# Cross-attention and mixture-of-experts layer on one core: zeroing, row loads, logits, gathers and sums put in another order

### What is the reference?

```python
def xattn(h, token_ids, Wg, Wu, Wd):            # all three are ctx, (4, 256, 256)
    expert_ids = min(clip(token_ids, 0, 12499) // 3125, 3)
    for e in range(4):
        y = (silu(h @ Wg[e].T) * (h @ Wu[e].T)) @ Wd[e].T
        out = where(expert_ids == e, y, out)
    return out

def ffn(x, sw1, sw2, sw3, ew1, ew2, ew3, wr):   # 8 experts, 2 chosen
    shared = (silu(x @ sw1.T) * (x @ sw3.T)) @ sw2.T
    top_p, top_i = top_k(softmax(x @ wr.T), 2)
    gates = sum(one_hot(top_i, 8) * (top_p / sum(top_p)), -2)
    eo = each expert: (silu(x @ ew1.T) * (x @ ew3.T)) @ ew2.T
    return shared + sum(eo * gates)

x = x + xattn(layernorm(x), ids, ctx, ctx, ctx)
x = x + ffn(layernorm(x), ...)
```

### Which lines change?

The work is the same, in another order and partly on other engines:

- `aux` is zeroed on VectorE instead of GpSimd, and the remainders of weight units 0 to 3 (`OWN`) are made on VectorE; before, only unit 0's was. SyncE's waits follow. GpSimd gathers the rows of x two per iteration.
- SyncE issues the loads of the first four `h2` tiles from iteration 8 on, ahead of the later weight units; units 12 to 14 come after the last store of `h2`.
- After the attention loop, the shared tiles 0 to 3 and the routing are written out one by one on each engine. The last logits, the choice and `rank` stand ahead of tile 2's products, not of tile 3's, and the last logits ahead of tile 1's. VectorE makes all 16 columns of `place2`.
- GpSimd starts gathers when `src` is known, ahead of two sums of shared tiles.
- ScalarE's Exp for the gates, and the Silu that brings its table back, stand ahead of the expert tiles instead of after tile k = 14.
- TensorE runs 12 small matmuls on constants ahead of the expert tiles.
- Two of the final sums stand one step earlier.

```diff
-EXP_AT = FIRST + 10
+OWN = 4
...
-                if n == NSTAGE:
-                    sp.wait_ge(s_dlo, 1)
-                elif NSTAGE < n < AHEAD + NSTAGE:
-                    sp.wait_ge(s_plo, n - NSTAGE)
-                elif n >= AHEAD + NSTAGE:
-                    sp.wait_ge(s_dlo, n - NSTAGE - AHEAD + 2)
+                j = n - NSTAGE
+                if 0 <= j < OWN:
+                    sp.wait_ge(s_dlo, j + 1)
+                elif OWN <= j < AHEAD:
+                    sp.wait_ge(s_plo, j - OWN + 1)
+                elif j >= AHEAD:
+                    sp.wait_ge(s_dlo, j - AHEAD + OWN + 1)
...
             for i in range(NS + 3):
-                if i + NSTAGE < AHEAD + NSTAGE:
+                if i + NSTAGE < AHEAD:
                     load_unit(i + NSTAGE)
                 if i >= 6:
                     store_h2(i - 6)
-                if 0 <= i - (NS + 3 - EARLY) < EARLY:
-                    load_rows(i - (NS + 3 - EARLY))
-            for n in range(AHEAD + NSTAGE, NU):
+                if 0 <= i - 8 < EARLY:
+                    load_rows(i - 8)
+            for n in range(AHEAD, NU):
                 load_unit(n)
...
             for i in range(-3, NS + 2):
                 scales(i)
-                if i == 0:
-                    pool.wait_ge(s_ctxlo, CE)
-                    pool.memset(aux[:, :], 0.0).then_inc(s_zero, 1)
-                for s in ((3, 4, 5) if i == -3 else (i + 8,)):
+                for s in (2 * i + 9, 2 * i + 10):
                     if s < NS:
                         gather_x(s)
-                if 1 <= i + 1 < AHEAD:
+                if OWN <= i + 1 < AHEAD:
                     low(i + 1)
...
-            pool.wait_ge(s_lof, 1)
-            for c in range(NPL):
-                pool.tensor_scalar(place2[:, c, :], iota[:, :], lof[:, c:c + 1], None,
-                                   ALU.is_equal).then_inc(s_place2p, 1)
-            for k in range(2, EARLY):
-                add_shared(k)
...
-            pool.wait_ge(s_slots, 2)
+            pool.wait_ge(s_slots, 1)
             for p in (0, 1):
                 pool.wait_ge(s_h2st[p], 16 * (TT // 2))
-            for k in range(FIRST - 3, NK):
-                if FIRST <= k + 3 < END:
-                    gather(k + 3)
+            for k in range(FIRST, FIRST + 3):
+                gather(k)
+            add_shared(2)
+            add_shared(3)
+            pool.wait_ge(s_slots, 2)
+            for k in range(FIRST + 1, NK):
+                if k + 2 < END and k + 2 >= FIRST + 3:
+                    gather(k + 2)
                 if not shared(k - 3):
                     put(k - 3)
...
-            for i in range(-2, NS + 3):
+            for i in range(-2, NS):
...
-                if i >= NS:
-                    ffn(i - NS - 1)
...
-            ffn(FIRST - 2)
-            silu2(FIRST - 1)
-            hidden_high(FIRST - 2)
-            take_shared(FIRST - 3)
-            hidden_high(FIRST - 1)
-            take_shared(FIRST - 2)
-            take_shared(FIRST - 1)
+            hidden_high1(NS - 1)
+            input_high(0)
+            norm2(NS - 3)
+            h2T_copy(NS - 3)
+            norm2(NS - 2)
+            silu2(0)
+            h2T_copy(NS - 2)
+            norm2(NS - 1)
+            input_high(1)
+            h2T_copy(NS - 1)
+            hidden_high(0)
+            silu2(1)
+            input_high(2)
+            take_shared(0)
+            hidden_high(1)
+            silu2(2)
+            input_high(3)
+            take_shared(1)
+            silu2(3)
+            hidden_high(2)
+            take_shared(2)
+            hidden_high(3)
+            take_shared(3)
+            act.wait_ge(s_lead, 1)
+            act.activation(expo[:, :], expo[:, :], ACT.Exp).then_inc(s_exp, 1)
+            act.activation(warm[:, :], part[:, :], ACT.Silu)
             for k in range(FIRST - 1, NK + 2):
                 ffn(k)
...
-                if k == EXP_AT:
-                    act.wait_ge(s_lead, 1)
-                    act.activation(expo[:, :], expo[:, :], ACT.Exp).then_inc(s_exp, 1)
-                    act.activation(warm[:, :], part[:, :], ACT.Silu)
...
-            for i in range(-3, NS + 5):
...
-                if i == 0:
-                    low(0)
+                if i == -1:
+                    dve.memset(aux[:, :], 0.0).then_inc(s_zero, 1)
+                if 0 <= i + 1 < OWN:
+                    low(i + 1)
...
             def place_onehots():
-                n = C - NPL
-                dve.tensor_tensor(place2[:, NPL:, :], lof[:, NPL:].unsqueeze(2).to_broadcast([P, n, P]),
-                                  iota[:, :].unsqueeze(1).to_broadcast([P, n, P]), ALU.is_equal).then_inc(s_place2, 1)
+                dve.tensor_tensor(place2, lof[:, :].unsqueeze(2).to_broadcast([P, C, P]),
+                                  iota[:, :].unsqueeze(1).to_broadcast([P, C, P]), ALU.is_equal).then_inc(s_place2, 1)
...
+            finish1(NS - 2)
+            hidden_low1(NS - 1)
+            stats_x2(NS - 2)
+            input_low(0)
+            aggregate2(NS - 2)
...
+            finish1(NS - 1)
+            order_logits(NS - 4)
+            stats_x2(NS - 1)
+            find_logits(NS - 4)
...
+            copy_logits(NS - 1)
+            order_logits(NS - 1)
+            find_logits(NS - 1)
             choose()
-            ffn(FIRST - 2)
+            gates()
+            hidden_low(0)
+            hidden(1)
             bases()
             find_slots()
-            hidden_low(FIRST - 2)
-            hidden(FIRST - 1)
+            input_low(2)
             places()
+            hidden_low(1)
             token_lists()
+            input_low(3)
             place_onehots()
-            hidden_low(FIRST - 1)
+            hidden(2)
             slots()
+            hidden_low(2)
+            hidden(3)
             tile_experts()
-            gates()
+            hidden_low(3)
             for k in range(FIRST - 1, NK + 2):
+                if k == NK:
+                    dve.wait_ge(s_gate, 1)
+                    finish(0)
+                    finish(1)
                 if k == NK + 1:
-                    dve.wait_ge(s_gate, 1)
-                    for r in range(EARLY):
-                        finish(r)
+                    finish(2)
+                    finish(3)
                 ffn(k)
                 if AHEAD <= AHEAD + k - FIRST < NU:
                     low(AHEAD + k - FIRST)
-                if k == EXP_AT + 1:
+                if k == FIRST + 1:
                     finish_gates()
...
-            for i in range(-1, NS + 4):
+            warm_up(16, ps_hid)
...
-                if NS <= i < NS + 3:
-                    ffn(i - NS - 1)
-            ffn(FIRST - 2, before_up=rank)
-            transpose_hid(FIRST - 2)
-            down(FIRST - 3)
-            transpose_hid(FIRST - 1)
-            down(FIRST - 2)
+            transpose_hid1(NS - 1)
+            rows_in(0)
+            logits(NS - 4)
+            transpose_h2(NS - 3)
+            attend_down(NS - 1)
+            up(0)
+            logits(NS - 3)
+            transpose_h2(NS - 2)
+            rows_in(1)
+            logits(NS - 2)
+            transpose_h2(NS - 1)
+            transpose_hid(0)
+            logits(NS - 1)
+            up(1)
+            rank()
+            rows_in(2)
+            down(0)
+            transpose_hid(1)
+            up(2)
+            rows_in(3)
+            down(1)
+            up(3)
             invert()
-            down(FIRST - 1)
+            transpose_hid(2)
+            down(2)
+            transpose_hid(3)
+            down(3)
+            warm_up(12, ps_in)
             for k in range(FIRST - 1, NK + 2):
                 ffn(k)
```

More of the change, by code:

```diff
@@ L38 @@
 NSTAGE = 3
-NPL = 2
 EPS = 1e-5
@@ L223, in build @@
         s_taken, s_rank, s_te = sem("taken"), sem("ranked"), sem("tile_experts")
-        s_lof, s_place2p, s_place2, s_tokens = sem("places_known"), sem("places_gpsimd"), sem("places"), sem("token_lists")
+        s_lof, s_place2, s_tokens = sem("places_known"), sem("places"), sem("token_lists")
         s_inv, s_slots = sem("slot_tokens_summed"), sem("slots_ready")
@@ L535, in ffn @@
             def ffn(k):
-                if 0 <= k < NK and k != FIRST - 1:
+                if FIRST <= k < NK:
                     silu2(k)
-                if 0 <= k + 1 < NK:
+                if k + 1 < NK:
                     input_high(k + 1)
-                if 0 <= k - 1 < NK and k - 1 not in (FIRST - 2, FIRST - 1):
+                if FIRST <= k - 1 < NK:
                     hidden_high(k - 1)
-                if k == FIRST - 2:
-                    take_shared(0)
                 if not shared(k - 2):
                     take_y(k - 2)
-            for i in range(-2, NS + 3):
+            for i in range(-2, NS):
                 if 0 <= i - 1 < NS:
@@ L764, in _ @@
             fix_tile = [dve.value_load(tb[0:1, b:b + 1], min_val=0, max_val=TT - 1) for b in range(NF)]
-            for i in range(-3, NS + 5):
```

(96 more changed lines are left out.)

### What did one profiled run look like?

How to read it: one execution, slowest core, us unless ns; L and a number is a source line. 1 busy time by engine, 2 the same in 40 slices (tenths; PEclk the granted TensorE clock), 3 DMA queues, 4 the chain that set the end, 5 groups by cost and what they waited for, 6 DMA issues and landing times.

```text
span 217.7 us, 3895 instructions
## 1 busy us (share of the span) xinstructions
PE 162.9 (75%) x1120; PEld 148.8 (68%) x1120; DVE 114.1 (52%) x329; ACT 97.7 (45%) x217; POOL 112.2 (52%) x154
## 2 busy tenths in 40 slices
PE   3315958888967883366999999979999999997100
PEld 3303847778957783355989899869998989996100
DVE  5772535767852479503747465466532425255930
ACT  3334626678742431014566565866535444432000
POOL 3378999787851014452175757636755232310770
PEclk9999975899999999559999999999999999999755
DMA  5822334454573000033356565632222321119420
GB/s 144 268 81 74 102 102 138 106 144 96 180 214 119 1 0 0 19 105 86 90 143 192 148 193 146 192 127 78 74 72 75 96 75 48 50 37 283 163 96 24
DMA packets 15313, 23.85 MB, mean 110 GB/s; under 512 B 2336, under 2 KB 10912, under 8 KB 15296
## 3 DMA queue, kind: packets, MB, share of 16 engines
q1 hardware_dynamic: 12176, 15.10, 24.4%
q0 software_dynamic: 3120, 8.52, 12.4%
HBM read 18.51 MB, written 5.11 MB: 108 GB/s over the span
## 4 chain that ended last, share of the span: by engine, by line
PE 58%; POOL 11%; issue 9%; DVE 7%; DMA 6%; ACT 5%; POOLq 1%; SPq 0%; DVEq 0%; ACTq 0%
PE ps L920 45%; PE ps L927 11%; POOL xa L360 3%; DMA stage<-in_w 2%; POOL rstd L383 2%; POOL w_lo L388 1%; DMA rows<-in_x,src 1%; DVE inT_lo L733 1%; POOL out L446 1%; DMA rows<-h_rows 1%; DMA rows<-h_rows,src 1%; DVE xa L879 1%; ACT inT_hi L505 1%; ACT silu L511 1%; PE ps L972 1%
## 5 line engine op out<-in xcount | busy, mean ns | idle before, releaser
L920 PE MATMUL ps<-w_hi,inT_hi 128*128 (+2 forms) x146 | 49.9, 342 | 12.2 <-DVE inT_lo L733 7.8
L920 PE MATMUL ps<-w_lo,inT_hi 128*128 (+2 forms) x146 | 47.6, 326 | 0.0
L920 PE MATMUL ps<-w_hi,inT_lo 128*128 (+2 forms) x146 | 47.4, 325 | 0.0
L733 DVE TENSOR_TENSOR inT_lo<-ps,inT_hi 128x256 fp32r<-128x256 f32 x31 | 13.2, 424 | 63.9 <-ACT inT_hi L505 63.9
L920 PEld LDWEIGHTS ps<-w_hi,inT_hi 128*128 128x128 f32 x146 | 29.2, 200 | 16.5 <-issue 11.8
L920 PE MATMUL ps<-w_hi,hidT_hi 128*128 (+1 forms) x115 | 37.9, 330 | 3.1 <-DVE hidT_lo L698 2.5
L920 PE MATMUL ps<-w_hi,hidT_lo 128*128 (+1 forms) x115 | 33.4, 290 | 0.0
L920 PE MATMUL ps<-w_lo,hidT_hi 128*128 (+1 forms) x115 | 33.3, 290 | 0.0
L511 ACT ACTIVATE silu<-ps 128x342 f32<-128x342 f32 x31 | 14.2, 457 | 39.9 <-PE ps L920 39.9
L920 PEld LDWEIGHTS ps<-w_lo,inT_hi 128*128 128x128 f32 x146 | 29.5, 202 | 0.0
L920 PEld LDWEIGHTS ps<-w_hi,inT_lo 128*128 128x128 f32 x146 | 29.2, 200 | 0.0
(11 more groups left out here) (162 smaller groups left out, 276.2 us busy)
## 6 DMA issues: line engine op xcount, KB each, us to landing
stage<-in_w SPq DMA_DIRECT2D x18, 342.0 KB, 3.3
stage<-in_w SPq DMA_DIRECT2D x9, 384.0 KB, 3.4
aux<-in_ctx SPq DMA_DIRECT2D x4, 256.0 KB, 4.5
h_rows<-h SPq DMA_DIRECT2D x8, 128.0 KB, 3.2
rows<-h_rows SPq DMA_DIRECT2D x8, 128.0 KB, 2.1
aux<-expert_rows_by_choice SPq DMA_DIRECT2D x4, 256.0 KB, 5.2
stage<-expert_rows_by_choice SPq DMA_DIRECT2D x4, 256.0 KB, 5.4
rows<-h_rows,src POOLq DMA_INDIRECT x23, 3.4
```

The costliest lines, as they stand in the source:

```text
L733: dve.tensor_tensor(inT_lo[:, par(k), :], ps_in[:, 0:D], inT_hi[:, par(k), :].bitcast(fp32), ALU.subtract).then_inc(s_lo, 1)
L920: last = pe.matmul(out, a, b, start=first and q == 0, stop=q == n - 1)
```

### How fast was the old version?

| | before |
|---|---|
| time, median of 3 (lowest to highest) | 219.95 us (219.94 to 221.0) |
| profiled execution, its own time | 219.54 us |
| span of the profile | 217.7 us |
| PE busy | 162.9 us (75%) |
| PE weight loads busy | 148.8 us (68%) |
| DVE busy | 114.1 us (52%) |
| ACT busy | 97.7 us (45%) |
| POOL busy | 112.2 us (52%) |
| chain that ended last, by engine | PE 58%, POOL 11%, issue 9%, DVE 7%, DMA 6%, ACT 5% |

### Did it help?

New time over old: 0.9548, so faster.

The changed kernel takes 210.67 us (median of 4 runs, 209.52 to 211.15); the kernel before took 220.44 us in the same rounds (219.94 to 221.0). The ratio is 0.9548, with a 95% interval of 0.9499 to 0.9598. The profiled execution took 210.68 us, its span is 208.8 us, 8.9 us less than before. The medians fell by 9.8 us; the profiled execution of the kernel before was 0.9 us shorter than its median, and all that is read from traces is counted against that execution.

A forecast was written before the change was run, and what follows sets the result against it. TensorE's products were taken to set the time only in part, with a chain of short steps and waits around them; 4.5 + 1.8 + 3.0 + 2.2 + 0.5 = 12.0 us off 219.95 gave 208.0 us, range 204.0 to 213.0.

The forecast's parts named there:

- Start of the loop: Start of the attention loop: zeroing and first four remainders move from GpSimd to VectorE, taking back 4.5 of 5.75 us.
- Row loads: Hand-over to the experts: loading the first h2 rows earlier takes back 1.8 of a 2.99 us wait.
- Hand-over: Attention to experts: with logits ahead, choices some 7 us and gathers about 9 us earlier; 3 us net expected.
- Exp just before the first expert input eats a part: Before the experts: ScalarE's Exp and return to Silu keep part of the earlier gathers from the experts; within 3 us net.
- Middle: Middle of the experts: Exp and the way back, 1.28 us each, make TensorE late by about 2.2 us; that goes away.
- End: Final sums: two stand a step earlier, worth 0.5 us at most, as the stores behind them follow one another.
- The other side: VectorE sets loop and hand-over, eating the gains; early Exp idles TensorE before the experts: 222 us; chance of slower 0.02.

### Why was the prediction right, and where its terms were not?

The forecast was 208.0 us, range 204.0 to 213.0; measured were 210.67 us against 220.44 before. The direction and the range held. Of the five terms, one came out as stated, one was 0.4 us too large, two were too small and the largest was lost outright. That the total stayed in the range is in part luck: 5.0 us too much at the start were met by 2.3 us too little in two other places.

**Main cause.** Most of the gain, 5.8 us of the 8.9 by which the span fell, lies between the loop's tile 7 and the first expert product, at the hand-over from attention to experts. The last logits, the choice of experts and the ranks no longer stand behind three shared tiles' products, and the rows that the new order needs are loaded in time. The choice was ready at 69.56 us instead of 76.79, the first gather of expert rows was issued at 80.70 instead of 90.40, and the first expert product started at 89.75 instead of 95.08. With the old order of the hand-over alone put back, the kernel took 214.78 us, 4.1 more than the changed one. With only the row loads put back behind the weight loads it took 216.18, 5.5 more. These two do not add: the new order puts tile 0's transposes in front of the last attention product, so it depends on the early load, and with the old order the early load was worth only 0.5 us up to the first shared product. With the old order 1.8 us of the hand-over's 4.0 were still gained; whether they come from the gathers ahead of two sums, from the one-hot columns made on VectorE or from the 12 small matmuls was not tried.

**Start of the loop: 4.5 us forecast, -0.5 measured. This step failed.** The step was that zeroing and three weight remainders leave GpSimd for an idle VectorE, and the wait for a weight load goes. The wait did go: where it had stood, from loop tile 3 to 5, the kernel took 6.1 us instead of 9.5, and from there to tile 7 another 0.6 less. But up to tile 3 it had lost 4.4 us (28.43 instead of 23.99), and tile 7 was normed at 41.86 instead of 41.39. Two things took the place of the work moved away. First, while VectorE zeroed (1.76 us) and made the remainder behind it (0.81 us), GpSimd was held up: an operation on 128 x 1 elements, 0.24 us otherwise, took 2.99. With the zeroing moved to 10 us that operation took 0.91 us and the loop was 1.45 us earlier at tile 7, though the whole kernel's time could not be told apart (210.23 us). Second, GpSimd now issues two gathers an iteration, each about 1 us and 0.3 us apart, so that an early iteration took 4.0 to 4.3 us; with one per iteration the loop was 1.4 us earlier, although the delay had only moved to a gather (3.45 us instead of 0.95); the median, 210.57 us, showed none of it. The forecast counted the work that left GpSimd and not the gather that came in its place, and it took the two engines for independent. The Trainium skill, in GPSIMD Engine Reference, Specifications, says that GpSimd's SBUF interfaces are shared with VectorE, with contention for VectorE instructions in a 2-port mode or with two SBUF inputs. By that, the trace agrees for the remainder, which has two such inputs: three other small GpSimd operations of 0.19 us took 0.62, 0.94 and 0.79 us beside one.

**Row loads: 1.8 us forecast, 1.8 measured,** as the change from loop tile 7 to the first shared product (22.99 us before, 21.21 after). The reason, a load that stood behind a weight load, is only half of it: with the early load and the old order the stretch took 22.44 us, so the load alone gives 0.5 us. That the size came out is in part luck; it takes the early load together with the new order.

**Hand-over: 3 us net forecast, 4.0 measured** (30.70 us from the first shared to the first expert product before, 26.68 after). The forecast of the choice 7 us and the gathers 9 us earlier held (7.2 and 9.7). The step "Exp just before the first expert input eats a part" held too: ScalarE's two table loads of 1.28 us stood from 85.85 to 88.65 us, TensorE waited 3.36 us for its input and its granted clock fell, so that the first expert product took 3.69 us. It had fallen in the kernel before, too, after a wait of 4.35 us for the gathered rows, and the product took 3.42 us there.

**Middle: 2.2 us forecast, 1.8 measured in the changed kernel's trace,** from the first expert product on. Counted from the third, behind the products at a fallen clock, it is 2.1 us (90.10 us to the last full group before, 88.03 after). With Exp put back in the middle the kernel took 209.24 us, 1.4 faster: the early part is 3.5 us shorter by the third expert product, and the middle costs 2.3 us again. Moving Exp was a loss inside a gain. The forecast had both halves, but it did not set them against each other.

**End: at most 0.5 us forecast, 1.8 measured. This term was undersized.** The reason given was that the stores follow one another. That is why the gain is whole, not why it is small: the eight stores took 9.1 us from the first to the last before and 9.2 after, so the end moves with the first one. It was issued 6.44 us behind the last full group of products instead of 8.35. With the four early sums together again the kernel took 212.94 us, 2.3 us more.

**The other side,** VectorE's added work in the hand-over setting the pace so far that the kernel gets slower (222 us), did not come as a whole, but two parts of it did. VectorE's zeroing and remainders did cost the start its gain, by holding up GpSimd. The early Exp did leave TensorE idle ahead of the experts, for 3.36 us against 1.02 without it. At the hand-over VectorE was busy for 4.29 us of the 5 us from 75 to 80, and the first gather of expert rows was still issued 9.7 us earlier.

The sum of the measured terms, -0.5 + 1.8 + 4.0 + 1.8 + 1.8, is the 8.9 us by which the span fell. The forecast's 12.0 was 3.1 too high: 5.0 too much at the start, 1.0 and 1.3 too little at the hand-over and the end, 0.4 too much in the middle, and nothing at the row loads. The medians fell by 9.8 us, as the profiled execution of the kernel before was 0.9 us shorter than its median.

### What carries over to other kernels?

Work moved off a loaded engine is worth its time only if nothing takes its place there, and if the engine that now does it does not hold the first one up: look at the smallest operations of the engine meant to be relieved, for one of 0.2 us that suddenly takes 3. Where a row of equal serial steps ends the kernel, an earlier first step is worth its full advance. Two reorderings that need each other, here logits first and rows early, are judged together: the row loads, thought to be worth 1.8 us, cost 5.5 when only they were undone, and gave 0.5 up to the first shared product when the order was the old one.

### What did the runs show of the hardware?

VectorE's zeroing of 128 x 2048 elements (1.76 us) with the remainder right behind it (0.81 us) held GpSimd up for as long as both ran: a 128 x 1 operation took 2.99 us instead of 0.24, and in another run the issue of a gather 3.45 us instead of 0.95. It isn't so for all of GpSimd's work: the same zeroing at 10.66 us ran beside two issues of gathers, which took 0.96 and 0.94 us. There the remainder, with its two SBUF inputs, did not follow: a statistics operation with one input did, at 12.37. So it may be the remainder queued behind the zeroing that holds GpSimd through both, and not the zeroing itself; no run tells the two apart. A larger case stands at the hand-over: a sum of 128 x 256 elements on GpSimd took 2.24 us instead of 0.74 while VectorE compared two SBUF inputs over 128 x 2048 elements for 2.28 us. It cost nothing there, as GpSimd still waited 1.19 us for the gather's indices afterwards.

TensorE's clock in the attention loop was worth about half a microsecond. Between 30 and 40 us the mean granted clock was 0.51 of full speed before and 1.00 after; before, TensorE waited 1.02 us up to 29.54 and 2.00 us up to 33.55, in the stretch with the wait for a weight load. From tile 5 to 7 the loop took 7.9 us before and 7.3 after. Two variants whose edit lies behind the loop show the same size: with the four early sums together, and with the old hand-over, the clock was 0.83 between 30 and 40 us, and from loop tile 4 to 7 they took 9.76 and 9.74 us instead of 9.26. The 16 small matmuls ahead of the loop, which the diff shows as added, stand in the kernel before as well; only the name of their bank is new.

Two table loads with their two small activations took 2.93 us here, from 85.85 to the next activation at 88.78 (1.28 us each load). The Trainium skill, in ScalarE: Activation LUTs, What ACT_TABLE_LOAD costs, gives 1283 ns a load, with which the trace agrees, and 2.66 us in all for a switch. An estimate from that page's figure is 5.3 us for two switches, which the trace does not bear out; the measurement decides.

TensorE's clock may decide a part of the spread. In the changed kernel it waited 3.36 us ahead of the experts and the granted clock fell towards the 1.2 GHz level (0.68 of full speed, as a mean of the 5 us after); the four runs lie within 1.6 us. With Exp in the middle the wait was 1.02 us, the clock stayed at 2.4 GHz there, and the four runs lie within 0.34 us. The slowest of the changed kernel's runs, 211.15 us, has the lowest mean granted clock of the whole run, 0.946; but 209.52 and 210.68 us have 0.967 and 0.968. That the clock makes this spread is therefore not shown.
